# Slots of two tiles, 2 MB in rows of 16 KB, in a covariance-attention kernel

## The chip, the cores and the metric

One core of one Trainium2 chip runs the whole kernel. The metric is the device time of one execution in microseconds; the time before is the median of three runs. A profile is one execution taken by the hardware profiler, with a span from the first to the last instruction.

## The reference, cut to what matters

`x` is 16 images of 256 channels by 128 x 128 pixels, float32; IC is 32. For each image:

```python
xf = x.reshape(b, c, m)                                   # 256 x 16384
g_x = einsum('ic,bcm->bim', g_w, xf) + g_b                # 32 x 16384
t = einsum('ic,bcm->bim', theta_w, xf) + theta_b          # 32 x 16384
mu = mean(t, axis=-1)
sigma = einsum('bim,bjm->bij', t, t) / m - mu mu^T
attn = softmax(sigma / sqrt(ic), axis=-1)                 # 32 x 32
y = einsum('bij,bjm->bim', attn, g_x)
out = einsum('ci,bim->bcm', w_w, y) + w_b + xf
```

The softmax needs all pixels of an image before the first output pixel of it can be made. Every input is read once and every output written once: 16 images x 16 MB each way.

## The kernel before

A *tile* is 2048 pixels (TILE, L21), so an image has 8 tiles, and each tile has two channel blocks of 128 (k = 0, 1). A *unit* is one tile of one block: 128 partitions x 2048 float32 = 128 rows of 8 KB = 1 MB. `ring` holds 24 units (SLOTS, L27), an image and a half. Unit u uses slot u % 24; inside an image the units go tile by tile, k = 0 then 1.

Each unit is loaded once, on SP's queue (`load`, L172), and its slot is overwritten in place with the output and then stored: by POOL's queue for images 0 to 14 (`store`, L208), by SP's for the last image (`store_last`, L177). The loads of units 0 to 23 wait for nothing. Each later one waits for the store of the unit 24 before it to have landed (`sp.wait_ge(stored[...])`, and `load(u + SLOTS)` behind it). So the loads follow the stores, one for one.

Per tile, phase one makes t (`theta`, PE L236; `copy_t`, ACT L335), turns it (`turn_t`, DVE L408) and adds its second moments and sum (`moments_of`, PE L243). After tile 7 `attention` folds the moments, takes the softmax on 32 x 32 and makes the matrix `v_sb` of attention times w_w. Phase two makes g x (`project`, PE L253; `copy_y`, ACT L341), multiplies it by `v_sb` (`expand`, PE L272) into `ps_out` in two halves of 1024 columns, and adds bias and x in place in `ring`. The adds are made either by DVE out of PSUM (`add_out`, L416) or by ACT copying to `shift` (`copy_wy`, L352) and POOL adding (`add_shift`, L202). `by_vector` says which: half 0 always DVE; half 1 DVE for k = 0, ACT and POOL for k = 1.

The order is written out by hand. `both_phases(image)` runs phase two of one image with phase one of the next, two tiles behind (LAG). Then `last_tile` ends phase one of the next image: projects of tile 0, moments of tile 6, theta of tile 7, a project of tile 1, moments of tile 7, attention.

Of the kernel before, what the change touches and what calls it, by code (L numbers as in the profile page):

```python
# [5 lines left out]
def covariance_attention_kernel(  # L6
# [22 lines left out]
    UNITS = TILES * KB  # L29
    SLOTS = 24  # L30
# [4 lines left out]
    assert KB == 2 and HALVES == 2  # L35
# [14 lines left out]
    for image in range(IMAGES):  # L50
        for n in range(TILES):
            for k in range(KB):
                for half in range(HALVES):
                    if by_vector(image, n, k, half):
                        dve_made += 1
                    else:
                        act_made += 1
                    MADE[image, n, k, half] = dve_made if by_vector(image, n, k, half) else act_made
# [4 lines left out]
    def units(image, n, k):  # L63
        return tiles(image, n) * KB + k
# [5 lines left out]
    def marks(image, n, k):  # L70
        return 16 * (units(image, n, k) // SLOTS + 1)


    def unit(u):
        return u // UNITS, u % UNITS // KB, u % KB

# [6 lines left out]
    with ctx:  # L83
# [7 lines left out]
        ring = sb("ring", [P, SLOTS, TILE])  # L91
# [35 lines left out]

        x_loaded = [sem(f"x_loaded{s}") for s in range(SLOTS)]
        stored = [sem(f"stored{s}") for s in range(SLOTS)]
        last_stored = [sem(f"last_stored{u}") for u in range(UNITS)]  # L130
# [24 lines left out]

        def spare(n):
            return (IMAGES * UNITS + n) % SLOTS

        def shift_of(image, n, k):
            return ring[:, spare(n), bass.ts(k, PAIR)] if image == LAST_IMAGE else shift[:]  # L160

        def block_of(image, n, k, half):
            return ring[:, slot(image, n, k), bass.ts(half, PAIR)]
# [4 lines left out]
        def _(sp):  # L168
            def load(u):
                image, n, k = unit(u)  # L170
                s = slot(image, n, k)
                sp.dma_start(ring[:, s], x_blocks[image, :, k, bass.ts(n, TILE)]).then_inc(x_loaded[s], 16)  # L172

            def store_last(n, k):
                sp.wait_ge(out_added, MADE[LAST_IMAGE, n, k, 0])
                sp.wait_ge(out_added if by_vector(LAST_IMAGE, n, k, 1) else shift_added, MADE[LAST_IMAGE, n, k, 1])
                sp.dma_start(out_blocks[LAST_IMAGE, :, k, bass.ts(n, TILE)], ring[:, slot(LAST_IMAGE, n, k)])\  # L177
                    .then_inc(last_stored[n * KB + k], 16)

            for u in range(SLOTS):  # L180
                load(u)
# [9 lines left out]
            for s in range(SLOTS):  # L191
                sp.wait_ge(stored[s], 16 * ((LAST_IMAGE * UNITS - 1 - s) // SLOTS + 1))
            for u in range(UNITS):
                sp.wait_ge(last_stored[u], 16)

        @block.gpsimd
        def _(pool):
            def add_shift(image, n, k):
                made = MADE[image, n, k, 1]
                x_of = block_of(image, n, k, 1)  # L200
                pool.wait_ge(wy_copied, made)
                pool.tensor_tensor(x_of, x_of, shift_of(image, n, k), ALU.add).then_inc(shift_added, 1)  # L202

            def store(image, n, k):
                s = slot(image, n, k)
                pool.wait_ge(out_added, MADE[image, n, k, 0])
                pool.wait_ge(out_added if by_vector(image, n, k, 1) else shift_added, MADE[image, n, k, 1])
                pool.dma_start(out_blocks[image, :, k, bass.ts(n, TILE)], ring[:, s]).then_inc(stored[s], 16)  # L208
# [7 lines left out]
            for image in range(IMAGES):  # L216
                for n in range(TILES):
                    for k in range(KB):
                        if not by_vector(image, n, k, 1):
                            add_shift(image, n, k)  # L220
                        if image < LAST_IMAGE:
                            store(image, n, k)

        @block.tensor
        def _(pe):
            def chunk(image, n, k, q):
                return ring[:, slot(image, n, k), bass.ts(q, CHUNK)]

            def theta(image, n):
# [3 lines left out]
                for k in range(KB):  # L233
                    pe.wait_ge(x_loaded[slot(image, n, k)], marks(image, n, k))
# [23 lines left out]
            def expand(image, n, k):  # L258
# [5 lines left out]
                for half in range(HALVES):  # L264

                    if units(image, n, k) > 0:
                        before = *unit(units(image, n, k) - 1), half
# [29 lines left out]
            def both_phases(image):  # L297
                for n in range(TILES):
                    expand(image, n, 0)
                    if n + 2 < TILES:  # L300
                        for k in range(KB):
                            project(image, n + 2, k)
                    if n > LAG:
                        moments_of(image + 1, n - LAG - 1)
                    expand(image, n, 1)
                    if n >= LAG:
                        theta(image + 1, n - LAG)
                for n in range(TILES - LAG, LAST):
                    moments_of(image + 1, n - 1)
                    theta(image + 1, n)  # L310
                last_tile(image + 1)
# [194 lines left out]
```

## Time and profile before

| | |
|---|---|
| median of 3 runs | 1290.77 us (1289.93 to 1295.04) |
| the profiled execution: time, span | 1289.75 us, 1288.0 us |
| mean granted TensorE clock | 0.940 |
| PE matmul busy | 1048.5 us (81%) |
| DVE / ACT / POOL busy | 575.9 / 332.1 / 450.2 us |
| HBM read and written | 268.57 + 268.44 MB, 417 GB/s over the span |
| packets | 73997, of 538.14 MB |

Busy time is the time in which an engine has an instruction in it; waiting and issuing DMAs aren't counted. "DMA" in the views of stretches is the mean busy share of the core's 16 DMA engines. A DMA of 1 MB is cut into 128 packets of one row each, and 16 small ones of 4 bytes that raise its semaphore, one for each engine; a DMA has landed when all 16 have.

### The profile page before, as it was taken

What the parts mean: (1) busy time and instruction counts of PE and PEld (TensorE: products, weight loads), DVE (VectorE), ACT (ScalarE), POOL (GpSimd) and SP (SyncE); (2) the same over time, 40 slices, a digit from 0 to 9 for tenths busy, and PEclk for the clock granted to TensorE, in tenths of its full rate; (3) what the DMA queues carried; (4) which work ended last, traced back from release to release, by engine and by line L of the source; (5) the groups of instructions that cost most, each with busy time, mean ns of one, the idle gap of its engine ahead of it and who ended that gap; (6) DMA issues with size and microseconds to landing.
All of it is one profiled execution on the core that took longest, in us unless ns stands there. A gap on an engine that the chain in (4) does not pass through costs nothing.

```text
span 1288.0 us, 17448 instructions
## 1 busy us (share of the span) xinstructions
PE 1048.5 (81%) x7392; PEld 358.4 (28%) x7392; DVE 575.9 (45%) x605; ACT 332.1 (26%) x456; POOL 450.2 (35%) x381
## 2 busy tenths in 40 slices
PE   5898978879688796877969779698796977969775
PEld 1332323323222232222323223222232222322221
DVE  1363635526264362543626436254362643626434
ACT  1232322213122231222313223122131322313233
POOL 0152533415244151442514415144151442514337
PEclk9999999979999898999989989889898988989988
DMA  9999999999999999999999999999999999999969
GB/s 392 421 417 425 426 426 427 426 427 425 426 426 426 426 426 426 426 426 416 423 426 424 427 403 426 426 409 426 416 422 425 421 425 416 415 426 420 425 283 392
DMA packets 73997, 538.14 MB, mean 418 GB/s; under 512 B 8224, under 2 KB 8384, under 8 KB 8384
## 3 DMA queue, kind: packets, MB, share of 16 engines
q1 hardware_dynamic: 39168, 285.23, 53.1%
q0 software_dynamic: 34560, 251.67, 46.5%
q8 instruction: 58, 0.95, 0.3%
q10 hardware_dynamic: 192, 0.13, 0.0%
q14 instruction: 19, 0.16, 0.0%
HBM read 268.57 MB, written 268.44 MB: 417 GB/s over the span
## 4 chain that ended last, share of the span: by engine, by line
DMA 49%; PE 35%; DVE 7%; ACT 3%; POOL 3%; issue 2%; SPq 1%; DVEq 0%; POOLq 0%
DMA out_dram<-ring 34%; DMA ring<-in_x_dram 15%; PE ps_out L272 14%; PE ps_y L253 11%; PE ps_t L236 5%; DVE ring L416 5%; PE ps_s L243 4%; POOL ring L202 3%; ACT shift L352 1%; PE ps_s L285 1%; SPq L172 1%; DVE tT L408 1%; ACT t_sb L335 1%; PE ps_s L279 1%; ACT t_sb L364 1%
## 5 line engine op out<-in xcount | busy, mean ns | idle before, releaser
L416 DVE SCALAR_TENSOR_TENSOR ring<-ps_out,weights_sb,ring 128x1024 f32<-128x1024 f32 x378 | 471.0, 1273 | 198.4 <-PE ps_out L272 197.2
L272 PE MATMUL ps_out<-y_sb,v_sb 32*128 32x512 f32 x2048 | 360.3, 649 | 49.1 <-DVE ring L416 38.5
L236 PE MATMUL ps_t<-ring,weights_sb 128*32 128x512 f32 x2048 | 270.4, 634 | 119.1 <-DMA ring<-in_x_dram 111.3
L208 POOL DMA_DIRECT2D out_dram<-ring x240 | 132.9, 554 | 628.8 <-DVE ring L416 566.4
L202 POOL TENSOR_TENSOR ring<-ring,shift 128x1024 f32<-128x1024 f32 x120 | 282.7, 2355 | 167.6 <-ACT shift L352 167.6
L408 DVE STREAM_TRANSPOSE tT<-t_sb 128x512 f32<-128x512 f32 x128 | 91.2, 713 | 456.6 <-ACT t_sb L335 430.3
L253 PE MATMUL ps_y<-ring,weights_sb 128*32 128x512 f32 x2048 | 284.1, 668 | 0.0
L352 ACT ACTIVATE shift<-ps_out,weights_sb 128x1024 f32<-128x1024 f32 x120 | 133.8, 1115 | 527.9 <-PE ps_out L272 527.9
L243 PE MATMUL ps_s<-tT 128*128 128x129 f32 x1024 | 155.1, 296 | 41.8 <-DVE tT L408 41.6
L272 PEld LDWEIGHTS ps_out<-y_sb,v_sb 32*128 32x128 f32 x2048 | 107.3, 186 | 248.7 <-issue 104.7
L243 PEld LDWEIGHTS ps_s<-tT 128*128 128x128 f32 x1024 | 130.3, 199 | 164.1 <-DVE tT L408 107.3
L335 ACT ACTIVATE t_sb<-ps_t,weights_sb 128x512 f32<-128x512 f32 x128 | 88.1, 688 | 278.3 <-PE ps_t L236 272.3
L236 PEld LDWEIGHTS ps_t<-ring,weights_sb 128*32 128x32 f32 x2048 | 51.0, 110 | 284.5 <-issue 139.4
L253 PEld LDWEIGHTS ps_y<-ring,weights_sb 128*32 128x32 f32 x2048 | 59.6, 118 | 183.3 <-issue 146.6
L341 ACT ACTIVATE y_sb<-ps_y,weights_sb 128x512 f32<-128x512 f32 x128 | 87.3, 682 | 31.4 <-PE ps_y L253 31.4
L202 POOL TENSOR_TENSOR ring<-ring 128x1024 f32<-128x1024 f32 x14 | 33.0, 2360 | 32.8 <-ACT ring L352 32.5
L285 PE MATMUL ps_s<-w_sb,t_sb 32*128 32x256 f32 x32 | 11.2, 428 | 15.7 <-DVE t_sb L435 15.7
L428 DVE TENSOR_SCALAR t_sb<-ps_s 32x32 f32<-32x32 f32 x16 | 2.9, 178 | 40.8 <-PE ps_s L282 40.8
L352 ACT ACTIVATE ring<-ps_out,weights_sb 128x1024 f32<-128x1024 f32 x14 | 15.6, 1116 | 19.8 <-PE ps_out L272 19.8
L362 ACT ACTIVATE t_sb<-ps_s 128x129 f32<-128x129 f32 x16 | 4.5, 280 | 38.1 <-PE ps_s L243 38.1
L285 PEld LDWEIGHTS ps_s<-w_sb,t_sb 32*128 32x128 f32 x32 | 4.7, 182 | 30.3 <-DVE t_sb L435 30.3
L279 PE MATMUL ps_s<-t_sb,ident 128*32 128x32 f32 x128 | 7.0, 199 | 5.9 <-ACT t_sb L362 5.9
(25 smaller groups left out, 51.0 us busy)
## 6 DMA issues: line engine op xcount, KB each, us to landing
ring<-in_x_dram SPq DMA_DIRECT2D x256, 1024.0 KB, 11.3
out_dram<-ring POOLq DMA_DIRECT2D x240, 1024.0 KB, 32.3
out_dram<-ring SPq DMA_DIRECT2D x16, 1024.0 KB, 5.1
weights_sb<-in_weights_dram ACTq DMA_DIRECT2D x1, 98.0 KB, 5.2
w_sb<-in_w_wT_dram ACTq DMA_DIRECT2D x1, 32.0 KB, 5.7
```

What stands on the lines that cost most here:

```text
L202: pool.tensor_tensor(x_of, x_of, shift_of(image, n, k), ALU.add).then_inc(shift_added, 1)
L208: pool.dma_start(out_blocks[image, :, k, bass.ts(n, TILE)], ring[:, s]).then_inc(stored[s], 16)
L236: mm = pe.matmul(ps_t[q * IC:(q + 1) * IC, :], theta_sb[:, k, :], chunk(image, n, k, q), start=(k == 0), stop=(k == KB - 1))
L243: mm = pe.matmul(ps_moments, tT[:, a, 0:P], tT[:, a, 0:P + 1], start=(n == 0 and a == 0), stop=(n == LAST and a == GROUPS - 1))
L253: mm = pe.matmul(ps_y[q * IC:(q + 1) * IC, :], g_sb[:, k, 0:IC], chunk(image, n, k, q), start=(k == 0), stop=(k == KB - 1))
L272: mm = pe.matmul(ps_out[:, half, c, :], v_sb[rows, bass.ts(k, P)], y_sb[rows, n % 2, :], start=True, stop=True)
L285: pe.matmul(ps_v, attn4, w_sb[:], start=True, stop=True).then_inc(v_done, 1)
L335: act.activation(t_sb[:], ps_t[:], ACT.Identity, bias=theta_bias[:]).then_inc(t_copied, 1)
L341: act.activation(y_sb[:, n % 2, :], ps_y[:], ACT.Identity, bias=g_bias[:]).then_inc(y_ready, 1)
L352: act.activation(shift_of(image, n, k), ps_out[:, 1, :, :], ACT.Identity, bias=w_bias[:, k:k + 1]).then_inc(wy_copied, 1)
L408: dve.transpose(tT[:, :, 0:P], t_sb[:].rearrange("p (a c) -> p a c", c=P)).then_inc(t_turned, 1)
L416: dve.scalar_tensor_tensor(out=x_of, in0=ps_out[:, half, :, :], scalar=w_bias[:, k:k + 1], in1=x_of, op0=ALU.add, op1=ALU.add).then_inc(ou ...
```

## The change

A slot holds two tiles of one block (WIDE = 4096 pixels, 2 MB, rows of 16 KB), and there are 12 slots: `ring` stays as large. A unit is now a pair of tiles of one block, and a DMA moves a whole slot, but for these, which stay at 1 MB in rows of 8 KB:

- loads of tiles 6 and 7 of image 0 and all loads of the last image (`single_load`),
- stores of tiles 0 and 1 of image 0 and all stores of the last two images (`single_store`).

A load of a slot waits for what was in the slot 12 units before to have landed, both halves of it where these were stored apart. Semaphores are kept for each slot and part (first tile, second tile, whole).

The outputs of all but the last image are made in the order of pairs: tile n and n + 1 of k = 0, then both of k = 1; of each pair the even tile's half 1 goes by ACT and POOL, the odd tile's by DVE. A store of POOL waits for both tiles. The last tiles of phase one, which now arrive together, are both handled at its end (`last_tiles`).

```diff
+    WIDE = 2 * TILE
+    UNITS = TILES // 2 * KB
+    SLOTS = 12
+    def single_load(image, n):
+        return image == 0 and n >= TILES - 2 or image == LAST_IMAGE
+    def single_store(image, n):
+        return image == 0 and n < 2 or image >= LAST_IMAGE - 1
+    def expands(image):
+        if image == LAST_IMAGE:
+            return [(image, n, k) for n in range(TILES) for k in range(KB)]
+        return [(image, n + i, k) for n in range(0, TILES, 2) for k in range(KB) for i in range(2)]
...
         if image < LAST_IMAGE:
-            return k == 0
+            return n % 2 == 1
...
-        ring = sb("ring", [P, SLOTS, TILE])
+        ring = sb("ring", [P, SLOTS, WIDE])
...
-            for u in range(IMAGES * UNITS - SLOTS):
-                sp.wait_ge(stored[slot(image, n, k)], marks(image, n, k))
-                load(u + SLOTS)
+            for u in range(IMAGES * UNITS):
+                image, n, k = unit(u)
+                loads = 2 if single_load(image, n) else 1
+                for i in range(loads):
+                    if u >= SLOTS:
+                        old_image, old_n, old_k = unit(u - SLOTS)
+                        freed(old_image, old_n + i, old_k)
+                        if loads == 1 and single_store(old_image, old_n):
+                            freed(old_image, old_n + 1, old_k)
+                    load(image, n + i, k)
...
             def store(image, n, k):
+                if single_store(image, n):
+                    for i in range(2):
+                        part, s, _ = STORED[image, n + i, k]
+                        made(image, n + i, k)
+                        pool.dma_start(out_blocks[image, :, k, bass.ts(n + i, TILE)], tile_of(image, n + i, k))\
+                            .then_inc(stored[part, s], 16)
+                else:
+                    part, s, _ = STORED[image, n, k]
+                    for i in range(2):
+                        made(image, n + i, k)
+                    pool.dma_start(out_blocks[image, :, k, bass.ts(n // 2, WIDE)], wide_of(image, n, k))\
+                        .then_inc(stored[part, s], 16)
...
-            def last_tile(image):
+            def last_tiles(image):
+                moments_of(image, LAST - 2)
                 for k in range(KB):
                     project(image, 0, k)
-                moments_of(image, LAST - 1)
+                theta(image, LAST - 1)
+                project(image, 1, 0)
+                if single_load(image, LAST):
+                    moments_of(image, LAST - 1)
                 theta(image, LAST)
-                project(image, 1, 0)
+                if not single_load(image, LAST):
+                    moments_of(image, LAST - 1)
                 moments_of(image, LAST)
                 attention(image)
```

The first place is PE at the end of phase one of a middle image (here image 1), from the theta of tile 6 to the first expand. `x_loaded` is the semaphore of a loaded slot, in the change with part (2 is the whole slot) and slot; L236, L243, L253, L272 are L306, L313, L323, L342 in the change. Before:

```order
L236 MATMUL ps_t<-ring,weights_sb 32x512 [waits x_loaded4,t_copied]
L236 MATMUL ps_t<-ring,weights_sb 32x512 [waits x_loaded5]
L253 MATMUL ps_y<-ring,weights_sb 32x512 [waits y_ready]
L243 MATMUL ps_s<-tT 128x129 [waits t_turned]
L236 MATMUL ps_t<-ring,weights_sb 32x512 [waits x_loaded6,t_copied]
L236 MATMUL ps_t<-ring,weights_sb 32x512 [waits x_loaded7]
L253 MATMUL ps_y<-ring,weights_sb 32x512 [waits y_ready]
L243 MATMUL ps_s<-tT 128x129 [waits t_turned]
L279 MATMUL ps_s<-t_sb,ident 32x32 [waits moments_copied]
```

and with the change:

```order
L323 MATMUL ps_y<-ring,weights_sb 32x512 [waits y_ready]
L306 MATMUL ps_t<-ring,weights_sb 32x512 [waits x_loaded2_2,t_copied]
L306 MATMUL ps_t<-ring,weights_sb 32x512 [waits x_loaded2_3]
L323 MATMUL ps_y<-ring,weights_sb 32x512 [waits y_ready]
L306 MATMUL ps_t<-ring,weights_sb 32x512 [waits x_loaded2_2,t_copied]
L306 MATMUL ps_t<-ring,weights_sb 32x512 [waits x_loaded2_3]
L313 MATMUL ps_s<-tT 128x129 [waits t_turned]
L313 MATMUL ps_s<-tT 128x129 [waits t_turned]
L349 MATMUL ps_s<-t_sb,ident 32x32 [waits moments_copied]
```

Before, the thetas of tiles 6 and 7 wait for different slots, and tile 6's moments stand ahead of tile 7's theta. Now both wait for the same two slots, and the moments of both tiles stand behind both thetas.

The second place is POOL, from the first add to the sixth store (image 0). Before, behind `shift`'s memset:

```order
L208 DMA out_dram<-ring 128x2048 [waits out_added]
L202 TENSOR_TENSOR ring<-ring,shift 128x1024 [waits wy_copied]
L208 DMA out_dram<-ring 128x2048 [waits shift_added,out_added]
L208 DMA out_dram<-ring 128x2048 [waits out_added]
L202 TENSOR_TENSOR ring<-ring,shift 128x1024 [waits wy_copied]
L208 DMA out_dram<-ring 128x2048 [waits shift_added,out_added]
```

and with the change:

```order
L256 TENSOR_TENSOR ring<-ring,shift 128x1024 [waits wy_copied]
L268 DMA out_dram<-ring 128x2048 [waits shift_added,out_added]
L268 DMA out_dram<-ring 128x2048 [waits out_added]
L256 TENSOR_TENSOR ring<-ring,shift 128x1024 [waits wy_copied]
L268 DMA out_dram<-ring 128x2048 [waits shift_added,out_added]
L268 DMA out_dram<-ring 128x2048 [waits out_added]
L256 TENSOR_TENSOR ring<-ring,shift 128x1024 [waits wy_copied]
L274 DMA out_dram<-ring 128x4096 [waits out_added,shift_added]
```

There is still one add of POOL for each 2 MB of output. It now stands ahead of the first store of the pair, and from the third pair on one store of 128 x 4096 takes the place of two of 128 x 2048.

## Rows read from the trace of the kernel before

**Rows 1.** The page: DMA in 40 equal slices, and DMA by queue.
```profile
DMA  9999999999999999999999999999999999999969
GB/s 392 421 417 425 426 426 427 426 427 425 426 426 426 426 426 426 426 426 416 423 426 424 427 403 426 426 409 426 416 422 425 421 425 416 415 426 420 425 283 392
...
q1 hardware_dynamic: 39168, 285.23, 53.1%
q0 software_dynamic: 34560, 251.67, 46.5%
```
**Rows 2.** The page: DMA issues, count, KB each, median us to landing.
```profile
ring<-in_x_dram SPq DMA_DIRECT2D x256, 1024.0 KB, 11.3
out_dram<-ring POOLq DMA_DIRECT2D x240, 1024.0 KB, 32.3
```
**Rows 3.** The DMA view of 440 to 460 us: packets, MB, share of 16 engines.
```profile
DMA packets 1165, 8.50 MB, mean 425 GB/s; under 512 B 128, under 2 KB 128, under 8 KB 128
...
q0 software_dynamic: 590, 4.31, 51.1%
q1 hardware_dynamic: 574, 4.18, 49.5%
q8 instruction: 1, 0.02, 0.3%
```
**Rows 4.** DMA view, one packet each, windows of 100, 9, 2 and 5 ns.
```profile
q0 software_dynamic: 1, 0.01, 19.3%
...
q0 software_dynamic: 1, 0.00, 6.2%
...
q10 hardware_dynamic: 1, 0.00, 112.5%
...
q8 instruction: 1, 0.02, 1168.8%
```
**Rows 5.** The chain that ended last, 1180 to 1288 us: start, us, what.
```profile
1186.17 32.47 DMA out_dram<-ring
1218.66 11.08 DMA ring<-in_x_dram
1229.78 1.98 PE ps_t L236 x8
...
1248.42 1.29 DVE ring L416
...
1251.02 1.29 DVE ring L416
```
**Rows 6.** Line L208, first store of images 5, 1 and 14 (440.7, 126.5, 1162.8 us).
```profile
L208 POOL DMA_DIRECT2D out_dram<-ring x1: 533/533/533, 440.7 to 440.7; - x1
...
  DVE ring L416: 27.5, 1
...
DMA to landing us min/median/max: 21.7/21.7/21.7
...
DMA to landing us min/median/max: 16.2/16.2/16.2
...
DMA to landing us min/median/max: 20.8/20.8/20.8
```
**Rows 7.** Timeline at the last load of image 5.
```profile
428.76 1.07 PE L236 MATMUL ps_t<-ring,weights_sb 128*32 128x512 f32 x8 [2.58 <-DMA ring<-in_x_dram]
...
429.90 0.69 ACT L335 ACTIVATE t_sb<-ps_t,weights_sb 128x512 f32<-128x512 f32 x1 [5.03 <-PE ps_t L236]
430.62 0.71 DVE L408 STREAM_TRANSPOSE tT<-t_sb 128x512 f32<-128x512 f32 x1 [8.35 <-ACT t_sb L335]
...
431.38 1.16 PE L243 MATMUL ps_s<-tT 128*128 128x129 f32 x8 [0.70 <-DVE tT L408]
```
**Rows 8.** Stretches by engine, granted clock, DMA share, GB/s; then DMA view of 1236:1242.
```profile
70.00:74.00 4.00, 4.00 (x36) 0.99 (x32) 1.92 (x3) 2.29 (x3) 2.36 (x1) 1.00 0.98 356
426.00:442.00 16.00, 10.85 (x82) 3.44 (x78) 4.34 (x9) 2.35 (x6) 0.53 (x1) 0.89 1.01 428
1234.00:1241.00 7.00, 5.13 (x42) 1.54 (x41) 2.58 (x8) 1.66 (x5) 0.00 (x0) 0.91 0.14 55
...
q0 software_dynamic: 22, 0.16, 6.3%
```

More of the change, by code:

```diff
@@ L34, in covariance_attention_kernel @@
     LAST_IMAGE = IMAGES - 1
-    assert KB == 2 and HALVES == 2
+    assert KB == 2 and HALVES == 2 and LAG == 2
+    def single_load(image, n):
[6 more added lines that the diff above has]
+        return [(image, n + i, k) for n in range(0, TILES, 2) for k in range(KB) for i in range(2)]
+    ORDER = [step for image in range(IMAGES) for step in expands(image)]
+    PLACE = {step: i for i, step in enumerate(ORDER)}
     def by_vector(image, n, k, half):
@@ L49, in covariance_attention_kernel @@
     dve_made = act_made = FREE
[L50 to L58, printed above, removed]
+    for image, n, k in ORDER:
+        for half in range(HALVES):
+            if by_vector(image, n, k, half):
+                dve_made += 1
+            else:
+                act_made += 1
+            MADE[image, n, k, half] = dve_made if by_vector(image, n, k, half) else act_made
     def tiles(image, n):
@@ L168, in _, with load, freed @@
         def _(sp):
[L169 to L172, printed above, removed]
+            def load(image, n, k):
+                part, s, _ = LOADED[image, n, k]
+                if part == WHOLE:
+                    sp.dma_start(wide_of(image, n, k), x_blocks[image, :, k, bass.ts(n // 2, WIDE)])\
+                        .then_inc(x_loaded[part, s], 16)
+                else:
+                    sp.dma_start(tile_of(image, n, k), x_blocks[image, :, k, bass.ts(n, TILE)])\
+                        .then_inc(x_loaded[part, s], 16)
+            def freed(image, n, k):
+                part, s, marks = STORED[image, n, k]
+                sp.wait_ge(stored[part, s], marks)
             def store_last(n, k):
@@ L215, in _ @@
             pool.memset(shift[:], 0.0).then_inc(shift_added, FREE)
-            for image in range(IMAGES):
-                for n in range(TILES):
+            for image in range(LAST_IMAGE):
+                for n in range(0, TILES, 2):
                     for k in range(KB):
[L219 to L222, printed above, removed]
+                        add_shift(image, n, k)
+                        store(image, n, k)
+            for n in range(TILES):
+                for k in range(KB):
+                    if not by_vector(LAST_IMAGE, n, k, 1):
+                        add_shift(LAST_IMAGE, n, k)
         @block.tensor
@@ L233, in theta @@
                 for k in range(KB):
-                    pe.wait_ge(x_loaded[slot(image, n, k)], marks(image, n, k))
+                    part, s, marks = LOADED[image, n, k]
+                    pe.wait_ge(x_loaded[part, s], marks)
                     for q in range(QUADS):
@@ L264, in expand @@
                 for half in range(HALVES):
-                    if units(image, n, k) > 0:
-                        before = *unit(units(image, n, k) - 1), half
+                    if PLACE[image, n, k] > 0:
+                        before = *ORDER[PLACE[image, n, k] - 1], half
                         pe.wait_ge(out_added if by_vector(*before) else wy_copied, MADE[before])
```

161 lines of the change are left out of this document (94 added, 67 removed).

## The prediction

> **What bounds the kernel now.** I read the page's 40 slices first: is any resource full all the time? The DMA row shows 9 in all but one slice, and the rate stands at 425 to 427 GB/s in most of them [rows 1]. PE is busy 81% of the span and falls far lower at each image's end, so it isn't full. In a middle stretch of 20 us the shares of the queues add up to 100.9% of 16 engines [rows 3]: no DMA engine idles there, and each packet overlaps its neighbour a little.
>
> Next I ask whether work is queued or only just arrives. A load lands 11.3 us after its issue, a store 32.3 us after [rows 2], though 1 MB at this rate takes 2.5 us. So several MB of stores always wait, and the loads follow the stores that land. The chain of waits says the same: store 32.47 us, load 11.08 us, then PE [rows 5]. A cycle of an image is as long as the queues make it. The DMA engines bound the kernel up to the landing of the last load at 1229.7 us (1218.66 + 11.08 [rows 5]).
>
> Behind that it is another regime. From 1229.7 us to 1288.0 there are 58.3 us: the last image's moments, softmax, and 16 units. DVE's adds follow each other by 2.60 us (1248.42, 1251.02 [rows 5]), more than the 2.46 us that 1 MB takes the DMA engines (below). The work sets this tail, and the change leaves its order, its loads and its stores at 1 MB. So the time is (time to the last load's landing) + 58.3, and only the first part can change.
>
> One thing more on the first part: from 1234 to 1241 us the DMA share is 0.14, and in 1236 to 1242 the store queue alone has 22 packets with 6.3% of 16 engines, which is one engine [rows 8]. One DMA engine is behind the 15 others by 7 us or more, and since a DMA has landed only when all 16 have, this one sets the pace.
>
> **What a packet costs.** The share of a window that holds one packet gives its length [rows 4]: 8 KB: 0.193 x 16 x 100 ns = 309 ns. 4 bytes: 0.062 x 16 x 9 = 9 ns. 784 bytes: 1.125 x 16 x 2 = 36 ns. From 784 to 8192 bytes that is 273 ns for 7408 bytes, or 36.9 ns per 1000 bytes; 784 bytes are worth 28.9 ns, so 7.1 ns of a packet don't depend on its size. Shares of 100.9% [rows 3] say that 0.9% of 309, some 3 ns, lie under the neighbouring packet. Net fixed part: 4.1 ns (8 KB), 6 ns (small one). Check with the 20 us: 320 us of engine time, less 0.94 for a fetch, over 8.50 MB / 8192 = 1037 packets is 307.7 ns each, small ones included [rows 3].
>
> **The change, part by part.**
>
> *Rows of 16 KB.* Wide loads: 12 MB of image 0 and 14 x 16 of images 1 to 14, 236 MB. Wide stores: 12 MB of image 0 and 13 x 16, 220 MB. That is 456 of 512 MB, all before the last load lands. Per MB each engine has 8 packets of 8 KB and a small one; now 4 of 16 KB and half a small one. Saved: 4 x 4.1 + 0.5 x 6 = 19.4 ns per MB, x 456 = **8.8 us**. No row shows a 16 KB packet of these queues. Upper end of the gain: the fixed part in full, 4 x 7.1 + 0.5 x 9 = 32.9 ns, x 456 = 15.0 us. Lower end: no gain (rows cut at 8 KB, or the fixed part wholly hidden), and beyond it a loss, for the only 16 KB packets in the trace, the instruction fetches, take 11.688 x 16 x 5 ns = 935 ns [rows 4], more than 2 x 309. I stay near the 8 KB row, since its packets have the same queue, memories and direction, while a fetch goes to an engine's instruction memory.
>
> *Irregular packets.* In 1236 to 1242 us the late engine takes 6.05 us for 19 packets of 8 KB, 316 ns each [rows 8], 8 ns over the 307.7. If half of that went with the packets and not with the bytes, 3648 packets of 8 KB (456 x 8) would give back 4 x 3648 = 14.6 us. If it goes with the bytes, nothing. I take 2 us.
>
> *Coarser waits.* A load now waits for 2 MB to land, a store for two tiles. Some 2.3 loads are under way before (11.3 over 4.9 us, which is 2 MB at 307.7 ns a packet); then it is one slot and a bit, and the load queue may run empty for moments. While stores wait, the engines give them the time: 0. Without that cover each would cost up to 4.9 us.
>
> *Each image's end.* The last load now brings tiles 6 and 7 together. Before, behind the last landing stand theta 1.07, copy 0.69, turn 0.71, moments 1.16 us of one tile [rows 7], then the rest of the chain to the first store at 440.7 us. Now those of two tiles stand there, partly side by side: between 1.07 and 3.6 us more, I take 2.5. The first store also waits for a second tile's add, one or two of DVE's 1.29 us [rows 5], against which it holds 2 MB. Together some 4 us, at most 6.2. The cover is the queue: the first store of image 5 lands 21.7 us after its issue, of image 14 20.8, of image 1 16.2 [rows 6]. Less its own 4.9 us there is work for 16.8, 15.9 and 11.3 us ahead of it. In 426 to 442 us the DMA share is 1.01 [rows 8]. Cost: 0.
>
> *First boundary.* In 70 to 74 us the rate is 356 GB/s for 425 [rows 8]: 4 x (1 - 356/425) = 0.65 us are lost, since few stores are out yet. Now the first wide load waits for two stores: between 0 and 4.9 us more, I take 1.
>
> *Order of the adds, and issues.* Still three halves of four by DVE and one by ACT and POOL; POOL issues fewer stores. PE, DVE and POOL have slack before 1229.7 us. 0.
>
> **Sum.** Against the profiled execution's 1289.75 us (span 1288.0 and 1.75 around it): -8.8 - 2 + 1 = -9.8, so 1280.0. The median shown is 1.0 above this execution: **1281 us**.
>
> The Trainium skill (DMA: Bandwidth & Descriptors, section "Why small descriptors are slow (HBM only)") counts some 3 bus cycles per packet beside one for each 32 bytes. By that, 8 KB take 259 and 16 KB 515: 0.6% less, an estimate of 6.5 us for the wide stretch where I have 8.8, and about 1283.
>
> **The rivals.**
>
> *B: the late engine catches up.* The 8 ns go with packets or descriptors, and the one engine that sets the pace gains on the others. Its lead to lose is the 7 us of [rows 8], then the 15 set the pace. Time: 1281 - 7 = 1274. For it: only one engine is late, so it isn't the memory in general. Against it: nothing shows what is special about it. The Trainium skill (same page, section "Latency and other measured facts") says that DMA engines 7 and 15 are usually slower, and guesses that the reading of the descriptors of GpSimd's DMAs is why; half as many descriptors would relieve it. That one engine is late agrees with [rows 8]; which one it is they don't tell.
>
> *C: no gain.* The rows are moved as two packets of 8 KB, or the fixed part is hidden. For it: overlap exists [rows 3]. Against: a packet of 16 KB does exist [rows 4]. Time: 1290.8, with the first boundary up to 1295.
>
> *D: slower, by the packets themselves.* A 16 KB packet takes more than two of 8 KB on a DMA engine, as the fetch does. Each engine has 456 x 4 = 1824 of them, so 3.5 ns more than two 8 KB packets cost 6.4 us and make it slower by 0.5%; at the fetch's 935 ns they would cost 1824 x 0.32 = 584 us, some 1870 us. For it: that one row. Against: 8 KB are already moved at the rate of larger sizes (36.9 ns per 1000 bytes is the slope, 37.7 the mean).
>
> *E: slower, by image ends.* The first wide store comes after the queue has run dry, at 14 ends. It takes a delay over 16 us where I have 4; each us beyond costs 14. With 17.3 us: 1281 + 18 = 1299. For it: waits of 2 MB on both sides add up. Against: [rows 6].
>
> **How the numbers follow.** A measurement of this kernel can tell about 0.5%, here 6.5 us: 1284.3 and 1297.2 are the bounds. Forecast 0.50 (1275 to 1286; 0.42 of it faster, 0.08 within), B 0.17 (faster), C 0.20 (0.18 within, 0.02 slower), D 0.06 (slower), E 0.07 (0.02 within, 0.05 slower). Faster 0.59, same 0.28, slower 0.13. The range of 1271 to 1293 holds the forecast, nearly all of B and C, and a little of E, and leaves out D.
>
> **What would show it.** Packets of data fall from 65536 to 512 x 128 - 456 x 64 = 36352, those of 4 bytes from some 8200 to 4600. A single packet of 16 KB takes some 610 ns. The rate in full slices rises from 426 to about 430 GB/s, and the last load lands near 1220 us. First stores of images 1 to 14 still land over 9 us after their issue, and no slice before the last two falls below 9. The last 58 us stay. I am wrong if 16 KB packets don't appear (C), if they take over 618 ns (D), if the slices at image ends show 8 or less (E), or if the stretch in which one engine works alone before the last image's stores is gone (B).

## The result, and the profile after

Before 1291.24 us (median of 6), after 1305.97 us (median of 6, 1302.77 to 1308.04). The ratio is 1.0108, with a 95% interval of 1.0092 to 1.0125: **slower by 1.1%**, where 1281 us was forecast. The profiled execution took 1305.21 us, with a span of 1303.3 us (before 1288.0), so 15.3 us of span are to be found.

The page of the kernel after: DMA in 40 slices, packets and queues, the shares of the chain, groups of instructions, issues.

```profile
DMA  9999999999999999999999999999999999999959
GB/s 396 385 385 427 396 430 420 396 432 401 430 408 430 428 412 429 412 428 430 418 427 398 428 429 421 429 413 426 414 417 429 428 428 410 432 426 426 425 225 389
DMA packets 41163, 538.11 MB, mean 413 GB/s; under 512 B 4576, under 2 KB 4736, under 8 KB 4736
...
q1 hardware_dynamic: 22176, 285.22, 52.6%
q0 software_dynamic: 18720, 251.67, 45.6%
...
PE 74%; DVE 18%; issue 3%; DMA 2%; ACT 2%; SPq 0%; DVEq 0%
...
L342 PE MATMUL ps_out<-y_sb,v_sb 32*128 32x512 f32 x2048 | 380.0, 691 | 159.0 <-DVE ring L502 149.5
...
ring<-in_x_dram SPq DMA_DIRECT2D x118, 2048.0 KB, 17.1
out_dram<-ring POOLq DMA_DIRECT2D x110, 2048.0 KB, 20.5
```

Against [rows 1, 2]: the best slices rose from 427 to 430 and 432 GB/s, as the packets promised, but every third or so now stands at 396 to 412. The DMA row still shows 9 nearly everywhere, so its digits are too coarse for this question. A store that landed after 32.3 us now lands after 20.5 with twice the bytes: there is much less work waiting in the queues. And the chain of waits has turned over. Before it was DMA 49% and PE 35% of the span; now it is PE 74% and DMA 2%. From the page before:

```profile
DMA 49%; PE 35%; DVE 7%; ACT 3%; POOL 3%; issue 2%; SPq 1%; DVEq 0%; POOLq 0%
...
L272 PE MATMUL ps_out<-y_sb,v_sb 32*128 32x512 f32 x2048 | 360.3, 649 | 49.1 <-DVE ring L416 38.5
```

So the same group of expands (L272) had idled 38.5 us for DVE's add; now L342 idles 149.5 us for it. The chain of 503 to 511 us shows how:

```profile
503.31 1.08 PE ps_out L342 x6
504.39 0.03 issue
504.42 1.30 DVE ring L502
505.71 0.14 issue
505.85 1.14 PE ps_out L342 x6
506.99 0.03 issue
507.01 1.29 DVE ring L502
508.31 0.04 issue
508.36 1.15 PE ps_out L342 x4
```

PE fills `ps_out`, DVE empties it, and each waits for the other: some 2.5 us for each half of 1024 columns, with no theta or project between them.

One packet alone, in a window of 10 ns of the kernel after, and then its DMA view of 472 to 476 us and of 544 to 548 us (packets, MB, share of 16 engines):

```profile
q1 hardware_dynamic: 1, 0.02, 381.9%
```
```profile
DMA packets 128, 1.72 MB, mean 430 GB/s; under 512 B 23, under 2 KB 23, under 8 KB 23
...
q0 software_dynamic: 121, 1.72, 100.5%
q1 hardware_dynamic: 7, 0.00, 0.1%
```
```profile
DMA packets 90, 1.34 MB, mean 336 GB/s; under 512 B 8, under 2 KB 8, under 8 KB 8
...
q1 hardware_dynamic: 90, 1.34, 98.2%
```

A packet of 16 KB takes 3.819 x 16 x 10 ns = 611 ns. In the second window no load moves, but for 7 small packets; the stores have the engines to themselves, at full rate. In the third no store moves: the engines are busy for 0.982 x 16 x 4 = 62.8 us, in which 82 packets of 16 KB are moved, 766 ns each where 611 would do. So in these 4 us about a fifth of the DMA time is lost inside packets, and a busy share of 98% doesn't show it. Before, in the same window:

```profile
DMA packets 239, 1.70 MB, mean 424 GB/s; under 512 B 32, under 2 KB 32, under 8 KB 32
...
q0 software_dynamic: 122, 0.87, 52.0%
q1 hardware_dynamic: 116, 0.82, 48.6%
```

Both queues share the engines evenly, and the rate is the full one.

Last, stretches of the kernel after (length, PE, PEld, DVE, ACT, POOL busy, granted clock, DMA share, GB/s), then of before:

```profile
60.00:80.00 20.00, 15.93 (x98) 4.44 (x98) 12.01 (x10) 5.24 (x7) 9.97 (x8) 0.87 0.75 286
...
500.00:520.00 20.00, 17.18 (x111) 6.03 (x104) 9.33 (x9) 4.97 (x6) 6.41 (x5) 0.91 1.01 430
```
```profile
60.00:80.00 20.00, 18.80 (x146) 5.67 (x144) 12.44 (x11) 6.50 (x9) 11.87 (x10) 1.00 1.01 412
```

At the first boundary a quarter of the DMA time is gone: 0.25 x 20 = 5 us, where before none was.

**An account of the 15.3 us.** From the records of all packets one can add up, per DMA engine: the time in which it idles; the time by which packets exceed 309 ns (8 KB) or 611 ns (16 KB), the *excess*; and what the packets should take. "Alone" is the time in 85 to 1225 us with at most one data packet of the other queue under way: loads alone means that the store queue is empty or nearly so, stores alone the same of the load queue. A period runs from an image's first expand to the next image's. All in us:

| | first expand | period 0 | mean period, images 1 to 14 | DMA idle (in period 0) | excess | loads alone | stores alone |
|---|---|---|---|---|---|---|---|
| before | 53.5 | 68.8 | 79.7 | 14.8 (0.1) | 13.1 | 12 | 17 |
| after | 57.9 | 78.7 | 79.8 | 29.6 (5.0) | 23.3 | 150 | 136 |

Packets should take 12.8 us less (1824 pairs by 7 ns on each engine), the small ones 2.1 us less; neighbours overlap by 5.4 us less, since there are fewer of them. Net gain 9.5 us. Excess +10.2, idle +14.8: 25.0 - 9.5 = 15.5, and the span grew by 15.3.

By place: the first expand comes 4.4 us later, period 0 is 9.9 us longer, the 14 periods after it together 1.3, and the rest is 0.3 shorter. So the middle images, where the gain was forecast, go no faster than before, and the loss is at the start. The account says where DMA time went. It doesn't say whether the queues made the engines late or the other way round; that is what the experiments are for.

### The profile page after: what moved, and what is told of

It reads as the page before. It is cut to its first block, busy times and chain, and to the rows that moved or that the text cites. A ratio compares the mean times of both kernels' runs of the same rounds, so it can differ in the third digit from the quotient of the medians.

```text
span 1303.3 us, 17226 instructions
## 1 busy us (share of the span) xinstructions
PE 1054.1 (81%) x7392; PEld 366.0 (28%) x7392; DVE 586.2 (45%) x605; ACT 336.6 (26%) x456; POOL 390.5 (30%) x271
## 4 chain that ended last, share of the span: by engine, by line
PE 74%; DVE 18%; issue 3%; DMA 2%; ACT 2%; SPq 0%; DVEq 0%
PE ps_out L342 26%; PE ps_t L306 20%; PE ps_y L323 17%; DVE ring L502 15%; PE ps_s L313 10%; DMA ring<-in_x_dram 2%; DVE tT L495 2%; ACT t_sb L417 1%; PE ps_s L355 1%; PE ps_s L349 1%; ACT t_sb L447 1%; ACT t_sb L445 0%; DVE t_sb L521 0%; DVE t_sb L515 0%; DVE t_sb L514 0%
## 5 line engine op out<-in xcount | busy, mean ns | idle before, releaser
L502 DVE SCALAR_TENSOR_TENSOR ring<-ps_out,weights_sb,ring 128x1024 f32<-128x1024 f32 x378 | 475.5, 1281 | 314.6 <-PE ps_out L342 313.4
L342 PE MATMUL ps_out<-y_sb,v_sb 32*128 32x512 f32 x2048 | 380.0, 691 | 159.0 <-DVE ring L502 149.5
L306 PE MATMUL ps_t<-ring,weights_sb 128*32 128x512 f32 x2048 | 278.7, 666 | 30.3 <-ACT t_sb L417 13.0
L323 PE MATMUL ps_y<-ring,weights_sb 128*32 128x512 f32 x2048 | 267.6, 635 | 0.0
L342 PEld LDWEIGHTS ps_out<-y_sb,v_sb 32*128 32x128 f32 x2048 | 108.6, 190 | 378.2 <-DVE ring L502 181.1
L313 PE MATMUL ps_s<-tT 128*128 128x129 f32 x1024 | 151.3, 291 | 30.8 <-DVE tT L495 30.8
L313 PEld LDWEIGHTS ps_s<-tT 128*128 128x128 f32 x1024 | 126.7, 194 | 122.1 <-issue 82.0
L306 PEld LDWEIGHTS ps_t<-ring,weights_sb 128*32 128x32 f32 x2048 | 61.7, 118 | 228.9 <-issue 151.2
L274 POOL DMA_DIRECT2D out_dram<-ring x110 | 62.9, 571 | 209.9 <-DVE ring L502 209.9
L323 PEld LDWEIGHTS ps_y<-ring,weights_sb 128*32 128x32 f32 x2048 | 58.8, 115 | 159.9 <-issue 135.4
L268 POOL DMA_DIRECT2D out_dram<-ring x20 | 11.2, 558 | 16.6 <-DVE ring L502 11.0
## 6 DMA issues: line engine op xcount, KB each, us to landing
ring<-in_x_dram SPq DMA_DIRECT2D x118, 2048.0 KB, 17.1
out_dram<-ring POOLq DMA_DIRECT2D x110, 2048.0 KB, 20.5
ring<-in_x_dram SPq DMA_DIRECT2D x20, 1024.0 KB, 15.2
```

The source lines that it names most:

```text
L274: pool.dma_start(out_blocks[image, :, k, bass.ts(n // 2, WIDE)], wide_of(image, n, k))\
L306: mm = pe.matmul(ps_t[q * IC:(q + 1) * IC, :], theta_sb[:, k, :], chunk(image, n, k, q), start=(k == 0), stop=(k == KB - 1))
L313: mm = pe.matmul(ps_moments, tT[:, a, 0:P], tT[:, a, 0:P + 1], start=(n == 0 and a == 0), stop=(n == LAST and a == GROUPS - 1))
L323: mm = pe.matmul(ps_y[q * IC:(q + 1) * IC, :], g_sb[:, k, 0:IC], chunk(image, n, k, q), start=(k == 0), stop=(k == KB - 1))
L342: mm = pe.matmul(ps_out[:, half, c, :], v_sb[rows, bass.ts(k, P)], y_sb[rows, n % 2, :], start=True, stop=True)
L502: dve.scalar_tensor_tensor(out=x_of, in0=ps_out[:, half, :, :], scalar=w_bias[:, k:k + 1], in1=x_of, op0=ALU.add, op1=ALU.add).then_inc(ou ...
```

## The experiments

**Theory 1: PE's order.** Outputs in pairs put expands back to back, and PE waits at each for DVE to empty `ps_out`; PE's own cycle becomes as long as a DMA cycle. **Theory 2: the coarse waits.** A load waits for 2 MB to land and a store for two tiles, so the queues run dry in turn, and the DMA engines lose more than the wide rows save. Each was tested without the other.

### The order alone

The change, its order on every engine kept, with every transfer at 1 MB:

```diff
-        return image == 0 and n >= TILES - 2 or image == LAST_IMAGE
+        return True
...
-        return image == 0 and n < 2 or image >= LAST_IMAGE - 1
+        return True
...
-                if single_load(image, LAST):
+                if image == 0 or image == LAST_IMAGE:
```

> The change's order of work on every engine, but all loads and stores 1 MB in rows of 8 KB. Theory 1 (the order of pairs makes PE's own cycle of an image about 79.6 us, as long as the DMA engines' cycle, so PE sets the pace): 1300 to 1310 us, no better than the change. Theory 2 (the order costs nothing; the waits for 2 MB on both sides delay loads and stores): 1288 to 1294 us, like the kernel before.

Measured: 1301.3 us, ratio 1.0070 (1.0044 to 1.0095). First expand at 56.3, period 0 78.4, the later ones 79.3, idle 18.9, excess 16.4, loads alone 26, stores alone 30. (All these are from the profiled execution, 1297.1 us, the lowest of the five.) It is at the low edge of what theory 1 gave. The order alone costs some 8 us, with every transfer at 1 MB in rows of 8 KB. By place it loses 2.8 us up to the first expand and 9.6 in period 0, and the 14 periods after are 6.2 us shorter together than before. The expands wait as in the change:

```profile
L342 PE MATMUL ps_out<-y_sb,v_sb 32*128 32x512 f32 x2048 | 381.1, 704 | 159.1 <-DVE ring L502 149.7
```

### The wide transfers alone

The change's 2 MB loads and stores, with the order of before on every engine (tile by tile; the wide store stands behind the odd tile's adds):

```diff
-        return [(image, n + i, k) for n in range(0, TILES, 2) for k in range(KB) for i in range(2)]
+        return [(image, n, k) for n in range(TILES) for k in range(KB)]
...
-            return n % 2 == 1
+            return k == 0
...
+                elif n % 2 == 1:
```

> The transfers of the change (2 MB, rows of 16 KB, the same edges of 1 MB) with the order of work of before on every engine; a store of 2 MB waits for the odd tile. Theory 1: PE's cycle is short again, the DMA engines bound the kernel at their new rate of 430 GB/s, 1276 to 1286 us. Theory 2: 1300 to 1310 us, since the coarse waits are all there.

Measured: 1304.94 us, ratio 1.0084 (1.0058 to 1.0109). Idle 23.4, excess 29.6, loads alone 160, stores alone 142. Rows of its page:

```profile
DMA 45%; PE 40%; DVE 7%; ACT 3%; POOL 3%; issue 2%; SPq 0%; DVEq 0%; POOLq 0%
...
L337 PE MATMUL ps_out<-y_sb,v_sb 32*128 32x512 f32 x2048 | 365.6, 670 | 51.0 <-DVE ring L481 40.4
L301 PE MATMUL ps_t<-ring,weights_sb 128*32 128x512 f32 x2048 | 267.4, 632 | 127.2 <-DMA ring<-in_x_dram 115.9
```

This kernel is called the wide kernel below. It came as theory 2 had it. The expands wait little (40.4 us), the thetas wait for loads (115.9), and DMA leads the chain again, yet the time is the change's. TensorE's busy time is that of before (1047.5 us for 1048.5), so it isn't its matmuls that take longer here. **Each part costs time by itself**, and they don't add: some 8 and 12 us against 15 for both.

### The change with its expands spread

```diff
                     expand(image, a, 0)
-                    expand(image, b, 0)
-                    if a > LAG:
-                        moments_of(image + 1, b - LAG - 2)
...
+                    expand(image, b, 0)
+                    if a > LAG:
+                        moments_of(image + 1, b - LAG - 2)
                     expand(image, a, 1)
-                    expand(image, b, 1)
...
+                    expand(image, b, 1)
```

(the first project stands between the expands of k = 0, the first theta between those of k = 1.)

> The change with PE's four expands of a pair spread apart: a project between the first two, a theta between the last two. Theory 1: PE waits less for DVE to empty ps_out (9.4 us per image in the change), its cycle falls by 4 to 6 us under the DMA engines' 78 us, 1280 to 1292 us. Theory 2: no difference from the change, 1303 to 1308 us.

Measured: 1300.49 us, ratio 1.0077 (1.0049 to 1.0104), between what the theories gave. Idle 30.5, excess 21.8. Some 5 us by the median; the profiled execution (1304.62) is the second highest of its five and shows little of it; TensorE's mean granted clock in it is 0.911, where the change has 0.922. Other work between expands helps, but the waits for 2 MB are left.

### With hardly any store traffic: each order's own cycle

The same cut in the change and in before: POOL's stores write an eighth of their bytes.

```diff
-                    pool.dma_start(out_blocks[image, :, k, bass.ts(n // 2, WIDE)], wide_of(image, n, k))\
+                    pool.dma_start(out_blocks[image, :, k, n * TILE:n * TILE + 512], wide_of(image, n, k)[:, 0:512])\
```

> The change with stores of POOL cut to an eighth of their bytes, so that the DMA engines can't be the bound (19 MB per image for 33.5); it leaves most of the output of images 0 to 14 out. Theory 1: the cycle of an image stays at 78 to 80 us, 1285 to 1303 us in all. Theory 2: the cycle falls to 70 us or less, 1150 us or less in all.

> The kernel before with stores of POOL cut to an eighth of their bytes; it leaves most of the output of images 0 to 14 out. It shows the cycle of an image that the engines' own work needs in the old order. If theory 1 of the first four runs is right in that the pair order lengthens it: 68 to 71 us per image where the change with short stores has 78.5, some 1140 to 1160 us in all. If not: about 78 us and 1280 us.

Measured: the change 1287.32 us, before 1151.82 us (one run each), both as theory 1 gave. Timeline of ACT, the end of `attention` of three images in a row, first the change with short stores, then before with them:

```profile
527.84 0.38 ACT L450 ACTIVATE v_sb<-ps_s 128x256 f32<-128x256 f32 x1 [1.28 <-PE ps_s L355]
...
606.34 0.39 ACT L450 ACTIVATE v_sb<-ps_s 128x256 f32<-128x256 f32 x1 [1.28 <-PE ps_s L355]
...
684.84 0.38 ACT L450 ACTIVATE v_sb<-ps_s 128x256 f32<-128x256 f32 x1 [1.28 <-PE ps_s L355]
```
```profile
540.28 0.38 ACT L367 ACTIVATE v_sb<-ps_s 128x256 f32<-128x256 f32 x1 [1.28 <-PE ps_s L285]
...
610.26 0.38 ACT L367 ACTIVATE v_sb<-ps_s 128x256 f32<-128x256 f32 x1 [1.28 <-PE ps_s L285]
```

The engines' own cycle is 78.5 us in the new order and 70.0 in the old (68.8 to 71.3 over its images). In the run with the order alone, the first ten gaps between such copies are 78.5 us each: there PE alone sets the pace. The old order has 10 us of slack under a DMA cycle of 79.7; the new one has 1, and under the 79.1 us that the forecast gain of 8.8 us over 15 images would give (79.7 - 0.6), half of that. Two gaps of the full change are 78.7 and 81.5 us:

```profile
535.32 0.38 ACT L450 ACTIVATE v_sb<-ps_s 128x256 f32<-128x256 f32 x1 [1.28 <-PE ps_s L355]
...
614.03 0.38 ACT L450 ACTIVATE v_sb<-ps_s 128x256 f32<-128x256 f32 x1 [1.28 <-PE ps_s L355]
...
695.57 0.38 ACT L450 ACTIVATE v_sb<-ps_s 128x256 f32<-128x256 f32 x1 [1.28 <-PE ps_s L355]
```

Two images in three go at PE's own pace. Every third is 2.8 us longer, all through the run, and the trace says by what: TensorE's granted clock. Two stretches of the change, each some 45 us behind the end of `attention`, the first in the image of 78.7 us, the second in that of 81.5:

```profile
580.00:600.00 20.00, 16.30 (x101) 5.86 (x93) 9.75 (x9) 4.29 (x5) 5.83 (x4) 0.91 1.01 430
660.00:680.00 20.00, 17.19 (x84) 5.42 (x83) 9.04 (x8) 3.99 (x5) 5.84 (x4) 0.74 1.00 428
```

The DMA share and the rate are alike, and over the whole image PE waits 9.4 us for DVE in both. But the clock is at its lower level (1.2 GHz, half of full speed) for 10.2 us in the shorter image and for 17.1 in the longer one, and PE is busy 64.8 and 67.6 us. Of the fifteen gaps of the run, the five of 81.5 us have 17.1 us at the lower level, and the ten others 10.2 (nine of 78.7 us, and the last of 80.1). Why the clock stays low longer in every third image isn't shown. The clock has a smaller part in the 8.5 us between the two orders: with short stores, PE is busy 64.6 us an image in the new one, with 10.2 us at the lower level, and 62.6 in the old one's image from 540 us on, with 3.5. The rest is waiting: 9.4 us for DVE's adds, where the old order has 2.2.

### Rows or waits

The wide kernel in the old order, but each 2 MB as two DMAs of 1 MB with rows of 8 KB behind one wait:

```diff
-                    sp.dma_start(wide_of(image, n, k), x_blocks[image, :, k, bass.ts(n // 2, WIDE)])\
-                        .then_inc(x_loaded[part, s], 16)
+                    for j in range(2):
+                        sp.dma_start(tile_of(image, n + j, k), x_blocks[image, :, k, bass.ts(n + j, TILE)])\
+                            .then_inc(x_loaded[part, s], 16)
```

and the same for the stores; a whole slot counts 32.

> e2 with each transfer of 2 MB issued as two DMAs of 1 MB in rows of 8 KB under the same waits (a slot counts as loaded or stored when both have landed). Theory A: the waits are what costs; 1300 to 1314 us, with excess and idle of the DMA engines as in e2. Theory B: rows of 8 KB bring it back to 1288 to 1294 us.

Measured: 1315.75 us, ratio 1.0170 (1.0130 to 1.0209), 2 us above what theory A gave; B is out. The waits are the wide kernel's and the rows are those of before. It stands 22.6 us above before, and the wide kernel 12.1, each against its own runs of before: the coarse waits cost some 22 us (17 to 27 by the interval), and the wide rows are worth 10 to 11, give or take 6. The term of 8.8 us fits that. Account for its profiled span (1308.9): excess +14.4, idle +6.4, together 20.8 of 20.9 us.

Then the coarse waits on one side only, still in rows of 8 KB (loads at 1 MB throughout, or stores):

```diff
-        return image == 0 and n >= TILES - 2 or image == LAST_IMAGE
+        return True
```

> e7 (8 KB rows everywhere) with only the stores coarse: a store of a pair is issued as two DMAs of 1 MB when both tiles are made, and a slot counts as stored when both have landed; loads 1 MB each with marks of their own. If the stores' side of the waits empties the queues in turn: 1305 to 1316 us, with 100 us or more in which one queue alone runs. If it is the loads' side: 1290 to 1297 us.

```diff
-        return image == 0 and n < 2 or image >= LAST_IMAGE - 1
+        return True
```

> e7 with only the loads coarse: a load of a pair waits for both tiles of the old slot, stores are 1 MB each, issued as each tile is made. If the stores' side empties the queues: 1290 to 1297 us. If the loads' side: 1305 to 1316 us, with 100 us or more in which one queue alone runs.

Measured: coarse stores 1298.76 us (1.0062, 1.0043 to 1.0081; loads alone 66, stores alone 80, excess 18.2), coarse loads 1303.35 (1.0092, 1.0074 to 1.0111; loads alone 140, stores alone 132, excess 24.3). Both expectations had one side free, and so each missed in part: both sides cost, the loads' side more, and 8 and 13 us make 21 of the 22.

### Wide on one side only

The wide kernel with stores at 1 MB, and with loads at 1 MB, the same two edits of one line as above, here with rows of 16 KB on the other side:

> The old order (as e2), loads as in the change (2 MB, rows of 16 KB), all stores 1 MB in rows of 8 KB. Theory A (the coarse waits empty the store queue at each image's end; loads alone are then moved while POOL, DVE and ACT work, and such load packets take some 10% longer): stores come as early as before, so fewer load packets run alone than in e2; excess over the base packet time under 20 us per engine where e2 has 29.6, time 1286 to 1296 us. Theory B (16 KB packets of loads are themselves slower): excess stays at 25 us or more, 1298 us or more.

> The old order, stores as in the change (2 MB), all loads 1 MB in rows of 8 KB. Theory A: a store still waits for two tiles and a slot is freed in steps of 2 MB, so the store queue empties at image ends; load packets alone are stretched by 8 to 12%, 8 KB rows or not; 1296 to 1306 us. Theory B: rows of the loads are 8 KB, so no more stretch than before: 1284 to 1292 us.

Measured: wide loads only 1313.1 us (1.0157, 1.0123 to 1.0190), wide stores only 1362.44 us (1.0523, 1.0478 to 1.0568). The first was expected at 1286 to 1296 by theory A, and theory B, 16 KB packets that are slower themselves, gave what came: 1298 or more, with an excess over 25 us (28.0). But B fails in the kernel above, whose rows are all of 8 KB and which has an excess of 27.5. The second is worse than any theory gave. Page of the kernel with wide stores only, and its DMA view of 472 to 476 us:

```profile
GB/s 394 388 399 428 388 431 371 400 427 337 427 369 400 426 345 430 371 402 426 341 430 375 398 425 342 429 371 398 427 347 429 373 396 427 343 429 404 401 352 393
...
L301 PE MATMUL ps_t<-ring,weights_sb 128*32 128x512 f32 x2048 | 266.7, 633 | 189.3 <-DMA ring<-in_x_dram 181.6
...
ring<-in_x_dram SPq DMA_DIRECT2D x256, 1024.0 KB, 22.7
out_dram<-ring POOLq DMA_DIRECT2D x110, 2048.0 KB, 15.2
```
```profile
DMA packets 232, 1.71 MB, mean 428 GB/s; under 512 B 23, under 2 KB 23, under 8 KB 23
...
q1 hardware_dynamic: 232, 1.71, 101.6%
```

The latencies have changed places against [rows 2]: stores of 2 MB land in 15.2 us, loads of 1 MB in 22.7. Where both queues have work, they move as many packets as each other, whatever the sizes: in the view of before at 544 to 548 us above, 122 and 116. Over all stretches of 2 us in 100 to 1220 us with more than 10 data packets of each queue, the median is 1.00 store packets for each load packet before, 1.03 with wide stores only and 1.00 with wide loads only. With 16 KB against 8 KB the stores then get two bytes for each byte of the loads, their queue is empty early, and the loads run on by themselves: loads alone 382 us, idle some 65 us (4 to 5 in each of periods 2 to 13), excess 40.6. The other way round, with wide loads, the load queue is the one that empties: stores alone 284 us, idle 29.5, excess 28.0. The Trainium skill (DMA: Bandwidth & Descriptors, section "Queues, rings and completion order") says that a DMA engine takes turns between the queues that have work, packet by packet; the medians above agree.

So the coarse stores cost 8 us in rows of 8 KB and 69 us in rows of 16 KB: most of it isn't the wait but the unlike packets. (Coarse loads: 13 and 20.) That the packets are alike on both queues is worth more than their size.

### The first boundary, and POOL's adds

The wide kernel with image 0's stores and the loads of images 0 and 1 at 1 MB:

```diff
-        return image == 0 and n >= TILES - 2 or image == LAST_IMAGE
+        return image <= 1 or image == LAST_IMAGE
...
-        return image == 0 and n < 2 or image >= LAST_IMAGE - 1
+        return image == 0 or image >= LAST_IMAGE - 1
```

> e2 with all transfers of image 0 and all loads of image 1 at 1 MB too. Theory A: the 4.8 us in which the DMA engines idle after the first expand fall to 1 us or less, later images stay as in e2: 1298 to 1303 us. Rival (the first boundary's idle time is made up later): no difference from e2, 1303 to 1307 us.

Measured: 1303.12 us (1.0093, 1.0073 to 1.0113), not to be told from the wide kernel's 1304.94. Period 0 goes from 75.0 to 71.2 us, but period 1 becomes 85.5. Idle in period 0 fell only to 3.1 us, where at most 1 was expected. What the boundary no longer loses is lost one image later.

The wide kernel with all halves of images 0 to 14 added by DVE; POOL has only its stores there, and ACT no copies for it (it still waits for each tile's last expand):

```diff
-            return k == 0
+            return True
```

> e2 with all adds of images 0 to 14 made by DVE out of PSUM, so that POOL and ACT make none there. Theory P (it is mainly POOL's adds that stretch load packets that run with no stores beside them): excess over the base packet time falls from 29.6 us per engine to 15 or less, 1288 to 1296 us. Theory D (any work on SBUF does it, DVE's now too): excess stays at 25 us or more and the time within 1300 to 1310 us.

Measured: 1308.06 us (1.0122, 1.0096 to 1.0148), excess 29.2 as against 29.6. The theory that POOL's adds stretch the packets fell; it came as theory D had it, which doesn't show that D's cause, any work on SBUF, is the right one.

## Why the prediction was wrong

**The forecast (A) named 1281 us; what came is on the side of E's 1299, and slower than that.** Step by step:

- *What bounds the kernel now*: right for before. But I read a bound and stopped: "PE is busy 81%" told me that PE wasn't full, not how near its own cycle was. It was 70 us of 79.7, which no single row showed. And in period 0 there was no slack at all: it took 68.8 us, as long as that cycle.
- *Rows of 16 KB, 8.8 us*: right. 611 ns a packet (some 610 forecast), 36352 of them and of 8 KB together, 430 to 432 GB/s in full slices, 9.5 us in the account, 10 to 11 us between two kernels that differ in the rows alone. C and D are out.
- *Irregular packets, 2 us*: wrong in sign. The excess rose from 13.1 to 23.3 us. (The reading behind it was rough: with the small packets counted as in the 307.7 ns, the late engine's 6.05 us over 19 packets are 318 ns and not 316.)
- **"Coarser waits ... 0": the first step that failed.** I had written that the load queue "may run empty for moments" and that the other queue covers it. It ran empty for 136 us and the store queue for 150, where before they had 17 and 12. The cover wasn't whole: in loads alone, packets are longer by some 10% in the mean, against 0.3 to 0.6% in the change with five or more store packets beside them. Idle DMA time came too: 5 us more in period 0, 5 in periods 1 to 13 together, and 16.3 us for 11.6 from period 14 on. Cost, with the order of before and rows of 8 KB: 22 us where I had 0.
- **"Order of the adds ... 0 ... PE ... have slack": the second.** PE had 10 us of slack an image, and the new order takes 8.5 of them: expands stand back to back and wait for DVE's adds. In the change it sets the pace of the middle images (78.7 us, its own cycle being 78.5, and 81.5 where the clock stays low longer), so what the rows save there can't show. By itself it costs some 8 us. The first expand also comes at 57.9 us for 53.5 (56.3 with the order alone, 55.7 with the wide transfers alone); what makes that up was not taken apart.
- *First boundary, 1 us*: wrong. 5 us of DMA time, and period 0 is 78.7 us for 68.8. Here too either cause is enough: 78.4 with the order alone, which is its own cycle of 78.5, 79.2 with coarse loads alone in the old order; coarse stores alone leave it at 68.8.
- **"Each image's end ... Cost: 0": the third, and the place where the cover failed.** It was to be a full store queue when the first store of an image comes. Before, it is: 1 to 13 store packets are under way then in images 1 to 14. In the change the queue is empty in every one of them; the last store packet has ended 0.6 to 6.0 us earlier (2.8 to 6.2 in the wide kernel). The first store lands 8.0 to 14.0 us after its issue, where before it took 16.2 to 22.0. Of some 10.6 us an image of loads alone, 7.8 lie in the first 15 us behind `attention`, and 7.2 of the 10.0 of stores alone in the 15 us from 10 to 25. 1.25 of the 1.48 us of excess an image lie in those 25 us. (These are means over images 1 to 13 of the change. Its own middle images go at PE's pace; in the wide kernel, where DMA leads the chain, the same emptying sets the time.) So E had the mechanism, a first wide store that comes after the queue has run dry, at every image's end, and it was right in "waits of 2 MB on both sides add up" (8 and 13 make 21). It was wrong in the form of the loss: the engines have loads to move there, so the DMA row stays at 9, and the time goes inside packets.
- *B, the late engine*: its stretch no longer matters; from 1200 us on the chain is PE and DVE.

Of the signs I gave, packet counts, packet length, the rate in full slices and the 9s of the DMA row all came out as forecast, beside a time 25 us off. They tested the gain. Two others did not come: the last load lands at 1234.1 us and not near 1220, with 69.2 us behind it and not 58; and first stores were to land over 9 us after their issue, where those of images 1 and 2 took 8.5 and 8.0. That one was meant to test the cover, and is too weak for it: a first store into an empty queue still takes 9 to 14 us in the other images, beside loads. The sign had to be "the other queue has work", which can be read only packet by packet.

What stays open: why packets are longer when loads run alone. The stretched ones are few (in the wide kernel 5% of load packets, nearly all of them 1.25 to 3 times their length), they come in groups of some 1 to 7 us, and nearly all lie in phase two, with 1.77 of the 1.93 us of excess an image in the 30 us behind `attention`; in 5 to 50 us, where loads run alone too, but always with more loads queued and nothing added, the mean is 1.01. Some start right after idle: with short stores in the order of before, load packets that start on engines mostly idle take 2.0 times their length. But more than half of the excess of the wide kernel has no idle ahead of it. Whether adds of DVE go with it depends on how one counts, in loads alone of the wide kernel: packets that overlap an add anywhere are at 1.13 and the others at 1.05, but a longer packet meets an add more easily, and those that start during an add are at 1.09 and the others at 1.14. POOL's adds can be left out without effect. The Trainium skill (SBUF — State Buffer, section "SBUF: two separate sides") holds that engines and DMA can't contend for this memory; by that rule the cause lies elsewhere, and no run here decides it.

## What to carry to other kernels

A larger transfer has two effects, and they should be measured apart: the rows (here a gain of about 10 us) and the waits that come with them (here 22 us, measured in rows of 8 KB). Where two queues cover each other, ask of a coarser wait not whether the engines stay busy but whether both queues stay filled, and keep the packets of both alike. Before an engine is given a new order under another bound, take the bound away (short stores cost one run) and read how long the engine's own cycle is; a busy share doesn't tell. Where stretches of equal work differ in time, read the granted clock as well.

## What the runs showed of the hardware

- Queues share the DMA engines by packets, not by bytes: where both have work, 1.00 to 1.03 store packets for each load packet, with rows alike or unlike. Wide stores beside loads of 8 KB: 1362 us; wide loads beside stores of 8 KB: 1313 us; both wide: 1305 us; both 8 KB with the same waits: 1316 us.
- A DMA share of 0.98 can hide a fifth of lost rate: 766 ns for a packet of 611 ns at 336 GB/s. The share and the GB/s have to be read together.
- A packet of 16 KB takes 611 ns and one of 8 KB 309 ns, 7 ns less than two; as there is less overlap between neighbours, 5.4 of the 14.9 us saved are given back.
- Images with the same work on TensorE differ by its granted clock: 78.7 us with 10.2 us at 1.2 GHz, 81.5 us with 17.1, in turn all through the kernel after.
